# Spill of the counts, split transfers and first-use waits at the stage borders of a graph transformer kernel

## The edit

The counts are stored to DRAM right behind the adjacency stage's last copy, and only the projection stage waits for that store. Transfers over 125 partitions become two, of 112 and 13. TensorE waits for the gate's weights, VectorE for gamma and beta, and both for the attention stage's memsets (`filled`), at their first use. In the attend stage the second head's u and v of the first pair are issued once VectorE has taken up the first. In `mix0` the softmax sums of a pair are gathered through DRAM as 20 rows of 125, inverted there, broadcast back and multiplied in during the next pair, in place of reciprocals over 128 partitions at the pair's end.

```diff
--- before.py
+++ after.py
@@ -61,6 +61,9 @@
             dve.wait_ge(filled, 5)
             dve.memset(g.pair_mask[0:64, 0:64], 1.0).then_inc(done, 1)
             dve.memset(g.pair_mask[64:128, 64:128], 1.0).then_inc(done, 1)
+
+
+SPRAY = ((0, 112), (112, TT))
 
 
 def stage_adjacency(nc, g, src, dst, x):
@@ -122,8 +125,12 @@
                     sp.dma_start(edge_rows[:, n], e.rearrange("(r g e) -> r g e", g=EG, e=TT)).then_inc(loaded, 16)
                 sp.wait_ge(vec, 12)
                 sp.dma_start(loop_row[0:1, :], loop_i[:, :]).then_inc(ranged, 16)
-                sp.dma_start(g.x_rows[:, :, :], x.rearrange("(t p) f -> p t f", p=TT)).then_inc(x_loaded, 16)
-                sp.wait_ge(x_loaded, 16)
+                for p0, p1 in SPRAY:
+                    sp.dma_start(g.x_rows[p0:p1, :, :], x.rearrange("(t p) f -> p t f", p=TT)[p0:p1]).then_inc(x_loaded, 16)
+                sp.wait_ge(kept, NT + 1)
+                for p0, p1 in SPRAY:
+                    sp.dma_start(g.counts_dram[p0:p1], g.counts_T[p0:p1, :, :]).then_inc(g.spilled, 16)
+                sp.wait_ge(x_loaded, 32)
 
             @block.gpsimd
             def _(pool):
@@ -341,7 +348,8 @@
                     w_v = w_of.rearrange("(k f) m -> f k m", f=P)
                     for k in range(kt):
                         sp.dma_start(w_sb[:, k], w_v[:, k]).then_inc(w_loaded[k], 16)
-                    sp.dma_start(bias_wide[:, :], b_of.rearrange("(o m) -> o m", o=1).partition_broadcast(TT)).then_inc(bias_loaded, 16)
+                    for p0, p1 in SPRAY:
+                        sp.dma_start(bias_wide[p0:p1, :], b_of.rearrange("(o m) -> o m", o=1).partition_broadcast(p1 - p0)).then_inc(bias_loaded, 16)
                 if gate is not None:
                     sp.dma_start(wg[:, :, :], gate[0].rearrange("(k f) e -> f k e", f=P)).then_inc(gate_loaded, 16)
                 if gamma is not None:
@@ -349,18 +357,20 @@
                     sp.dma_start(gb[:, 1], beta.rearrange("(k p) -> p k", p=P), allow_slow_non_contiguous=True).then_inc(gb_loaded, 16)
                 if gamma_rows is not None:
                     for i, part in enumerate((gamma_rows, beta_rows)):
-                        sp.dma_start(gb_rows[:, i], part.rearrange("(o m) -> o m", o=1).partition_broadcast(TT)).then_inc(gb_loaded, 16)
+                        for p0, p1 in SPRAY:
+                            sp.dma_start(gb_rows[p0:p1, i], part.rearrange("(o m) -> o m", o=1).partition_broadcast(p1 - p0)).then_inc(gb_loaded, 16)
                 if refill is not None:
-                    sp.dma_start(*refill).then_inc(refilled, 16)
-                    sp.wait_ge(refilled, 16)
+                    for p0, p1 in SPRAY:
+                        sp.dma_start(refill[0][p0:p1], refill[1][p0:p1]).then_inc(refilled, 16)
+                    sp.wait_ge(refilled, 32)
                 if y_dram is not None:
                     for t in range(NT):
                         sp.wait_ge(flat_ready, t + 1)
-                        for p0, p1 in ((0, 112), (112, TT)):
+                        for p0, p1 in SPRAY:
                             sp.dma_start(y_dram[t * TT + p0:t * TT + p1, :], flat[p0:p1, t % 3]).then_inc(y_stored[t % 3], 16)
                         if total_out is not None:
                             sp.wait_ge(totalled, t + 1)
-                            for p0, p1 in ((0, 112), (112, TT)):
+                            for p0, p1 in SPRAY:
                                 sp.dma_start(total_out[t * TT + p0:t * TT + p1, :], total[p0:p1, t]).then_inc(total_stored, 16)
                     sp.wait_ge(gate_kept, NT)
                     sp.dma_start(gate[1], logit[:, :]).then_inc(gate_stored, 16)
@@ -400,14 +410,14 @@
                     op.then_inc(turned, 1)
 
                 def gates(t):
+                    if t == 0:
+                        pe.wait_ge(gate_loaded, 16)
                     pe.wait_ge(kept, t + 1)
                     for k in range(KT):
                         op = pe.matmul(ps[5 + 2 * (t % 2)][0:wg.shape[2], 3 * TT:4 * TT], wg[:, k], y_tile[:, t % 2, k],
                                        start=(k == 0), stop=(k == KT - 1))
                     op.then_inc(gate_summed, 1)
 
-                if gate is not None:
-                    pe.wait_ge(gate_loaded, 16)
                 for s in range(NT + LAG + 1):
                     if s < NT and source:
                         sum_up(s)
@@ -513,18 +523,18 @@
                     to = flat[:, t % 3] if i == norms - 1 else z_rows[:, t]
                     dve.tensor_scalar(to, of[:, t], mv[:, i, t, 0:1], rstd[:, i, t:t + 1], ALU.subtract, ALU.mult).then_inc(normed[i], 1)
                     if gamma_rows is not None:
+                        if t == 0:
+                            dve.wait_ge(gb_loaded, 64)
                         dve.wait_ge(normed[i], t + 1)
                         dve.tensor_tensor(flat[:, t % 3], flat[:, t % 3], gb_rows[:, 0], ALU.mult).then_inc(gained, 1)
                         dve.wait_ge(gained, t + 1)
                         dve.tensor_tensor(flat[:, t % 3], flat[:, t % 3], gb_rows[:, 1], ALU.add).then_inc(shifted, 1)
 
                 if linear is not None:
-                    dve.wait_ge(bias_loaded, 16)
+                    dve.wait_ge(bias_loaded, 32)
                     if times is not None:
                         dve.tensor_scalar(bias_wide[:, :], bias_wide[:, :], times, None, ALU.mult).then_inc(bias_timed, 1)
                         dve.wait_ge(bias_timed, 1)
-                if gamma_rows is not None:
-                    dve.wait_ge(gb_loaded, 32)
                 for s in range(NT + LAG):
                     for i in reversed(range(norms)):
                         if 0 <= s - fold - i - 1 < NT:
@@ -569,7 +579,6 @@
         a_turned = g.sem("gatp_a_turned")
         row_kept = g.sem("gatp_row_kept")
         stored = g.sem("gatp_stored")
-        spilled = g.sem("gatp_counts_spilled")
         ps = g.psum
         with nc.Block() as block:
             @block.gpsimd
@@ -585,11 +594,10 @@
                         sp.dma_start(w_rows[64 * h:64 * h + 64, n, 64 * h:64 * h + 64], w).then_inc(loaded, 16)
                 for n, a in enumerate((W["L0_gnn_attn_l"], W["L0_gnn_attn_r"])):
                     sp.dma_start(attn_rows[:, n], a.rearrange("(p h) e -> p (h e)", h=2)).then_inc(loaded, 16)
-                sp.dma_start(g.counts_dram, g.counts_T[:, :, :]).then_inc(spilled, 16)
                 sp.wait_ge(row_kept, NT)
                 sp.dma_start(g.a1_dram, a1_rows[:, :]).then_inc(stored, 16)
                 sp.wait_ge(stored, 16)
-                sp.wait_ge(spilled, 16)
+                sp.wait_ge(g.spilled, 32)
 
             @block.tensor
             def _(pe):
@@ -746,7 +754,8 @@
             def _(sp):
                 def load_uv(p, h):
                     for wide_t, o in ((u_wide, 0), (v_wide, H)):
-                        sp.dma_start(wide_t[:, h], g.uv_dram[bass.ds(p * 2 + h + o, 1), :].partition_broadcast(TT)).then_inc(uv_loaded[h], 16)
+                        for p0, p1 in ((0, 112), (112, TT)):
+                            sp.dma_start(wide_t[p0:p1, h], g.uv_dram[bass.ds(p * 2 + h + o, 1), :].partition_broadcast(p1 - p0)).then_inc(uv_loaded[h], 16)
 
                 def load_next(p):
                     for h in range(2):
@@ -763,8 +772,9 @@
                     for h in range(2):
                         sp.dma_start(den[own[h], :], inv_dram[NT * h:NT * (h + 1), :].rearrange("(o b) n -> o (b n)", o=1).partition_broadcast(64)).then_inc(inv_loaded, 16)
 
-                for h in range(2):
-                    load_uv(0, h)
+                load_uv(0, 0)
+                sp.wait_ge(high_s, 1)
+                load_uv(0, 1)
                 load_next(0)
                 with sp.Fori(1, KT - 1) as p:
                     spread(p - 1)
@@ -833,7 +843,7 @@
                 def raise_(p, i):
                     h, j = i // NT, i % NT
                     if j == 0:
-                        dve.wait_ge(uv_loaded[h], 32 * p + 32)
+                        dve.wait_ge(uv_loaded[h], 64 * p + 64)
                     dve.wait_ge(used, n2 * p + i + 1)
                     dve.scalar_tensor_tensor(out=ring[:, i % SLOTS], in0=v_wide[:, h], scalar=g.a1_shift[:, j, bass.ds(2 * p + h, 1)],
                                              in1=u_wide[:, h], op0=ALU.add, op1=ALU.max).then_inc(high_s, 1)
@@ -933,13 +943,14 @@
             return flat.rearrange(f"p ({' '.join(names)}) -> p {' '.join(names)}", **sizes)
 
         w = own_part(KT, 3, P)
-        q = own_part(N)
+        query = own_part(N)
         q_low = own_part(N)
         k = own_part(NT, P)[0:TT]
         k_low = own_part(NT, P)[0:TT]
         v1 = own_part(NT, 2 * P)[0:TT]
         kv = own_part(2, P)
-        inv = own_part(N)
+        den = own_part(N)
+        few = g.sb(c, "mix0_den_few", [2 * NT, TT], F32)
         a1_wide = g.sb(c, "a1_wide", [TT, 2, N], F32)
```

(87 more changed lines are left out.)

## What the kernel has to compute

```python
xn = _layernorm(x)
# graph attention: 12 heads of 64
ft = einsum('nhd,ed->nhe', hh, W_fc)
a1, a2 = (einsum('nhd,hd->nh', ft, a) for a in (attn_l, attn_r))
e = leaky_relu(a1[src] + a2[dst], 0.2)
alpha = exp(e - m[dst]); alpha = alpha / segment_sum(alpha, dst)[dst]
gnn = relu(res + segment_sum(alpha * ft[src], dst))
# linear attention ("mix0")
q, k = elu(q) + 1, elu(k) + 1
attn = einsum('bhnd,bhmd->bhnm', q, k)
attn = attn / sum(attn, axis=-1)
mix = einsum('bhnm,bhmd->bhnd', attn, v) @ w_proj + b_proj
x = x + gnn + mix
...
# second layer: graph convolution, another linear attention, then
x = x + _attention(_layer_norm(x, ln1_g, ln1_b), qkv_w, qkv_b, proj_w, proj_b)
xn = _layer_norm(x, ln2_g, ln2_b)
out = x + _moe_mlp(xn, gate_w, w1, b1, w2, b2)
```

## Baseline

| what | value |
|---|---|
| median of 3 runs | 3286.45 us |
| the profiled execution | 3285.61 us, span 3283.7 us, mean granted clock 0.94 |
| busy | TensorE 2808.9 us (86%), VectorE 1859.4 us (57%), ScalarE 775.9 us (24%) |
| DMA | 129.30 MB, mean 39 GB/s |
| 345 to 385 us | TensorE busy 22.18 of 40 us, granted clock 0.71, DMA share 0.29 |
| 385 to 430 us | TensorE busy 22.63 of 45 us, granted clock 0.69, DMA share 0.26 |
| 500 to 980 us | TensorE busy 405.84 of 480 us, VectorE 380.08 us |
| store of the u and v rows | issued 815.64 us, the next stage's first transfer 818.04 us |
| attention stage | first weights issued 2065.27 us |
| last projection stage | first weights issued 2867.43 us |
| projection behind mix0 | first weights issued 724.67 us, first matmul 729.30 us |
| mix0, first pair | first weights issued 400.80 us, first matmul 407.37 us |

### One profiled run, no edit

How to read it: one execution, slowest core, us unless ns; L and a number is a source line. 1 busy time by engine, 2 the same in 40 slices (tenths; PEclk the granted TensorE clock), 3 DMA queues, 4 the chain that set the end, 5 groups by cost and what they waited for, 6 DMA issues and landing times. The chain is left out here.

```text
span 3283.7 us, 34811 instructions
## 1 busy us (share of the span) xinstructions
PE 2808.9 (86%) x10948; PEld 1845.0 (56%) x10949; DVE 1859.4 (57%) x3035; ACT 775.9 (24%) x1346; POOL 102.0 (3%) x109
## 2 busy tenths in 40 slices
PE   6887499978788866899999968699998999795998
PEld 4555376755334344555677755466666666554665
DVE  7887289972899962810064646445446455454222
ACT  0112211110556631110011115132332322300121
POOL 0000000000000000000000000100000000000222
PEclk9999699989899977999999979899999999996999
DMA  1000211111111101000100010100000000026632
GB/s 51 0 0 0 100 38 59 40 59 75 58 62 51 49 8 34 34 0 0 32 21 27 16 34 1 31 1 15 0 15 15 0 15 0 17 90 223 174 82 47
DMA packets 89351, 129.30 MB, mean 39 GB/s; under 512 B 15890, under 2 KB 68072, under 8 KB 88905
## 3 DMA queue, kind: packets, MB, share of 16 engines
q1 hardware_dynamic: 83235, 110.11, 9.9%
q0 software_dynamic: 6048, 18.31, 2.6%
HBM read 106.44 MB, written 24.83 MB: 40 GB/s over the span
## 5 line engine op out<-in xcount | busy, mean ns | idle before, releaser
L893 PE MATMUL bank<-gat_ring,ft_one 125*128 125x418 f32 x720 | 279.0, 528 | 69.9 <-DVE gat_ring L843 69.9
L1756 PE MATMUL bank<-att_prob,att_v 125*128 125x418 f32 x720 | 286.0, 513 | 2.7 <-ACT att_raw L1814 2.7
L1869 DVE TENSOR_REDUCE att_top<-bank 125x1 f32<-125x418 f32 x360 | 203.4, 589 | 143.2 <-PE bank L1728 138.6
L1821 ACT ACTIVATE att_prob<-bank 125x418 f32<-125x418 f32 x360 | 162.5, 521 | 418.4 <-PE bank L1746 418.3
L893 PEld LDWEIGHTS bank<-gat_ring,ft_one 125*128 125x128 f32 x720 | 130.1, 191 | 216.8 <-issue 109.2
L253 PE MATMUL bank<-y_mem,hot_dst 125*125 x1125 | 215.9, 345 | 35.9 <-DVE y_mem L201 31.7
L253 PEld LDWEIGHTS bank<-y_mem,hot_dst 125*125 x1125 | 154.0, 137 | 96.9 <-issue 56.4
L1036 DVE CUSTOM_DVE_ANT_0 counts_T<-a_wide,no_edge 125x1250 bf16<-125x1250 f32 x120 | 174.9, 1458 | 54.2 <-DMA a_wide<-a_rows_dram 35.2
L201 DVE TENSOR_SCALAR y_mem<-node_ids,edge_cols 125x1250 f16 x375 | 203.5, 543 | 0.0
L1880 DVE RECIPROCAL att_inv<-att_raw 64x1250 f32<-64x1250 f32 x12 | 95.5, 7959 | 174.6 <-ACT att_raw L1814 174.6
L806 ACT ACTIVATE gat_ring<-gat_ring,a_cols 125x1250 f32<-125x1250 f32 x120 | 159.3, 1335 | 131.6 <-DVE gat_ring L838 130.8
(11 more groups left out here) (391 smaller groups left out, 4143.2 us busy)
## 6 DMA issues: line engine op xcount, KB each, us to landing
moe_w<-in_L_ffn_w_dram SPq DMA_DIRECT2D x16, 1152.0 KB, 14.6
a_wide<-a_rows_dram SPq DMA_DIRECT2D x12, 610.4 KB
u_wide<-uv_rows_dram SPq DMA_DIRECT2D x12, 610.4 KB
v_wide<-uv_rows_dram SPq DMA_DIRECT2D x12, 610.4 KB
counts_T<-in_L_mix_w_qkv_dram SPq DMA_DIRECT2D x18, 384.0 KB, 4.3
mix_w<-in_L_mix_W_qkv_dram SPq DMA_DIRECT2D x18, 384.0 KB, 3.4
att_w<-in_L_ffn_qkv_w_dram SPq DMA_DIRECT2D x18, 384.0 KB, 4.3
counts_dram<-counts_T SPq DMA_DIRECT2D x1, 6103.5 KB
```

Of the source, the lines that this page charges most:

```text
L893: op = pe.matmul(ps[3 * h + n][:, 0:w], ft_one[:, h, j], ring[:, i % SLOTS, c0:c0 + w], start=(j == 0), stop=(j == NT - 1))
L1756: op = pe.matmul(ps[n][:, 0:wd], v[:, j, h:h + 2], prob[:, i % 2, c0:c0 + wd], start=(j == 0), stop=(j == NT - 1))
L1869: dve.tensor_reduce(top[:, s % MC // NC, s % NC:s % NC + 1], ps[6 + s % 2][0:TT, 0:wd], AX_X, ALU.max).then_inc(reduced, 1)
```

## A guess before measuring

The kernel was taken as a row of stages, each border costing whatever ends last there, with steady work untouched. Terms 21 + 4 + 7.5 + 6 - 2 = 36.5 us, from 3286.45 to about 3250 us, between 3240 and 3264.

## On the chip

The edit saved 1.1% of the run time.

| | before | after |
|---|---|---|
| median of 4 runs | 3286.8 us (3285.94 to 3292.01) | 3251.91 us (3246.32 to 3252.61) |
| profiled execution | 3285.61 us, span 3283.7 us | 3252.61 us, span 3250.1 us |
| VectorE busy | 1859.4 us | 1818.2 us |
| TensorE busy | 2808.9 us | 2813.4 us |

The ratio after to before is 0.9887, with a 95% interval from 0.9870 to 0.9904: 34.9 us less. The span lost 33.6 us, and a table of landmarks shows where: starts of the same piece of work in the two profiled executions. The last column is before minus after, so a step in it is time won or lost between two landmarks.

What follows compares the result with a forecast made beforehand.

Steps and rivals of the forecast that it cites:

- The store of the counts: Border after the projection stage: issued near 316 us, the 50 us store ends early, next stage starts near 379.3 us; 21 us.
- The attention stage's memsets and the last projection's gate weights: Starts of both stages: with waits at first use, TensorE waits only for the stage's weights; 4 us and 7 to 8 us.
- The rows u and v at the attend stage's start: Attend stage's start: waits for one head's u and v, not two, in 112-row transfers over more DMA engines; 6 us.
- The division moved by one pair: mix0: TensorE sets the period, so nothing won per pair; DRAM round trip behind the last pair loses some 2 us.
- The way to the other side: mix0: division's DRAM transfers queue behind loads, stalling TensorE 8 us a pair, about 3290 us; within 0.2% 0.04, slower 0.02.

## Looking back

### Why the prediction was right, and which of its reasons were not

The measured 3251.91 us lies 1.9 us from the predicted 3250 us; the gain was 34.9 us where 36.5 us were forecast. The main cause of the gain is the cut of one transfer: the store of the counts as 112 and 13 partitions in place of 125. With that single edit the kernel before went from 3288.16 to 3268.88 us, 19.3 of the 34.9 us. That the largest term of the forecast came out is luck: it was worked out from the store's early issue, and the change happened to cut the store as well.

- **The store of the counts, predicted 21 us, measured 20.2 us at the border: right in size, wrong in reason.** The prediction took the store's 50 us as given and expected that an issue near 316 us would have it over in time. With the store put back into its old place but cut in two, the kernel took 3250.92 us, so with the cut the early place was worth nothing that these runs can measure. Early but whole, it took 3263.07 us, because the next stage's weights, issued 31 us behind the store, had landed in full only when it was through, and TensorE waited 22.51 us for them in place of 8.36 us. The step that failed is the one that put this gain down to the place alone. It left out the cut, though the prediction saw that 112 rows spread over more DMA engines and used that for u and v; and it put at nothing what the loads behind an uncut store would wait. By an estimate from these runs, 19.3 us for the cut less the 12.2 us that early but whole lost, the early place alone would have won some 7 us. The DMA share of 0.31 while the store ran, five engines of 16, was in the profile before.
- **The attention stage's memsets and the last projection's gate weights, for which TensorE waited at the head of its programs, predicted 4 and 7 to 8 us, measured 4.5 and 9.5 us: right in kind, the second undersized.** With these waits put back at the head of the programs the kernel took 3264.96 us, 14.0 us more. The last projection's first matmul came 2.8 us after its first weights were issued, not the 4.6 us that the prediction read from another stage.
- **The rows u and v at the attend stage's start, predicted 6 us, measured 4.9 us from issue to first pass (12.1 to 7.2 us).** The prediction named two reasons, the cut and the wait for one head instead of two. With both heads' transfers issued at once the start took 6.9 us in a single run, so that wait does nothing here; VectorE's first pass waits for the first head's semaphore alone in both kernels. The cut is left as the cause.
- **The division moved by one pair, predicted nothing per pair and 2 us lost behind the last: right.** VectorE was busy 41 us less and the span gained nothing by it, because TensorE set the pair's period, 50.85 us in both kernels. Behind the last pair the gather, the small reciprocal and the broadcast took 2.4 us more than the reciprocals had. With the division put back at the pair's end and all else kept the kernel took 3247.37 us, against 3250.92 us with it moved and the cut store late. The intervals of the two overlap, but 2.2 us of the difference shows at this border, so this part of the change is a small loss.
- **The way to the other side, a stall of 8 us in mid pair, did not come:** the period stayed, so the gathered sums were back in time.
- **Not foreseen:** 3.3 us of the lead were lost where the change should cost nothing, 1.9 us between the attend stage's start and the attention stage's, and 1.4 us within the attention stage. About 1 us shows at the end of the attend stage, where TensorE's matmuls ran at the lower of its two clock levels for longer (see the last section). Another 0.5 us shows in the feed-forward stage's 108 matmuls (40.90 against 40.42 us), and 0.7 us in the attention stage's first 36 (14.94 against 14.26 us). Border by border, 20.2 us for the store, 2.4 lost behind the pairs, 4.5 net at the attend stage, and 4.5 and 9.5 for the waits, add up to 20.2 - 2.4 + 4.5 + 4.5 + 9.5 = 36.3 us; less 3.3 us that is 33.0 us of the 33.6 us of span. What moves the clock's rise by a few microseconds was not tried.

The change also cut the load of x and the load that brings the counts back. Neither shows a gain. The projection stage, which follows the load of x, starts its matmuls at 357.1 us before the change and at 357.2 us after it; from the first matmul of the stage that loads the counts back to the next stage's first transfer it is 88.7 and 89.2 us.

### What to carry to other kernels

Before a long transfer is moved to hide it, read the DMA share while it runs. Here a share of 0.31 was five of 16 engines at work, and cutting 125 partitions into a multiple of 16 and a rest (112 and 13) raised the rate from 127 to 364 GB/s in the same place. A long transfer on few engines wins less early than it seems: here the loads behind it waited for its end, and the kernel took 12.2 us more than with the store cut. Where a helper's wait stands at the head of a program, ask which instruction needs it; moved to first use, such waits at two stages gave 14.0 us. And before work is taken off an engine, ask whether another engine waits for it: VectorE was busy 41 us less here, and the pairs stayed at 50.85 us.

### What the runs showed of the hardware that was not expected

- One transfer of 125 partitions kept the DMA share at 0.31 and moved 127 GB/s, with five packets under way at a time; two of 112 and 13 kept it at 0.99 and moved 353 GB/s, with sixteen under way for most of it. The Trainium skill, "DMA: Bandwidth & Descriptors", section "Why a DMA increments its semaphore by 16 and not by 1", says that the number of DMA engines is the largest up to 16 that divides the slowest dimension, other than 1, of both sides. That gives 5 for 125, 16 for 112 and 13 for 13; the packets in these traces agree for 125 and 112, and none shows the 13 by itself.
- Loads of 3 and 16 KB issued 31 us and more behind the whole store landed in full only when it ended, though eleven of the 16 engines had no part in it: TensorE's wait for them rose from 8.4 to 22.5 us. Of the weights' 256 packets, 176 (eleven in sixteen) ran at once and 80 (five in sixteen) ten microseconds later, as the store ended. The Trainium skill, "DMA: Bandwidth & Descriptors", section "Queues, rings and completion order", says that each DMA engine takes descriptors in ring order. The packets agree: the share of each load that falls on the store's five engines waits behind it. The records do not name the engines.
- At the end of the attend stage TensorE takes up work after 14 us of waiting, at the lower of its two clock levels (1.2 and 2.4 GHz; granted clock 0.50): pairs of matmuls over 416 columns take about 1.6 us, and 0.86 us once the clock has risen (1.00). TensorE in the kernel before, and then after:

```profile
1197.76 1.73 PE L882 MATMUL bank<-y_mem,w_res 128*128 128x418 f32 x2 [14.16 <-DVE gat_agg L855]
...
1200.68 1.31 PE L882 MATMUL bank<-y_mem,w_res 128*128 128x416 f32 x2
1201.83 0.86 PE L883 MATMUL bank<-gat_agg,ident 128*128 128x416 f32 x2
```

```profile
1175.50 1.73 PE L892 MATMUL bank<-y_mem,w_res 128*128 128x418 f32 x2 [14.23 <-DVE gat_agg L865]
...
1178.42 1.59 PE L892 MATMUL bank<-y_mem,w_res 128*128 128x416 f32 x2
1179.81 1.60 PE L893 MATMUL bank<-gat_agg,ident 128*128 128x416 f32 x2
```

With the same instructions behind the same wait, the clock rose in the third pair before the change and only after the fourth behind it, which is about 1 us of the 3.3 us lost. It was not one run's accident: with the store cut alone the third pair was again the one that sped up (1.23 us), and in the five kernels made from the changed one it was the fourth or the fifth. Which part of the change moves it stays open.
